# A causal mask moved from TensorE matmuls into the VectorE pass that takes the row maximum

## The diff under test

The 4 mask matmuls of a step go. A 128 x 256 float32 mask lies in SBUF: zeros in the left half, the lower triangle of zeros and -1e30 above it in the right half. DVE adds it to the scores of one head and one row tile (128 or 256 columns), multiplies by -1, writes that to `probs` and takes the minimum along the row in one instruction; there are 8 of them in a step where there were 4 maxima. ACT reads `probs` in SBUF in place of the scores in PSUM and writes it in place, one head at a time. PE starts the next scores when DVE has read the last ones, and no longer waits for ACT.

```diff
-                pool.affine_select(causal[:, :], causal[:, :], [[-1, P]], ALU.is_ge, MASKED, base=0, channel_multiplier=1)
+                pool.affine_select(mask[:, P:L], mask[:, P:L], [[-1, P]], ALU.is_ge, MASKED, base=0, channel_multiplier=1)
...
# ACT, step S
                         for j in range(4):
-                            act.wait_ge(s["max_ready"], 2 * (QUADS * b + g) + j // 2 + 1)
+                            act.wait_ge(s["max_ready"], 4 * (QUADS * b + g) + j + 1)
                             for t in range(T):
-                                last = act.activation(probs[:, j, S_COL[t]], S_ps[:, j, S_COL[t]], ACT.Exp, bias=negmax[:, t, j:j + 1])
+                                last = act.activation(probs[:, j, S_COL[t]], probs[:, j, S_COL[t]], ACT.Exp, scale=-1.0, bias=negmax[:, t, j:j + 1])
...
# DVE, step S
-                        dve.wait_ge(s["s_ready"], QUADS * b + g + 1)
-                        for j in (0, 2):
+                        stand(dve, s["s_ready"], QUADS * b + g + 1, s["stood"])
+                        for j in range(4):
                             for t in range(T):
-                                last = dve.tensor_reduce(negmax[:, t, j:j + 2], S_ps[:, j:j + 2, S_COL[t]], AX.X, ALU.max, negate=True)
+                                last = dve.tensor_tensor_reduce(probs[:, j, S_COL[t]], S_ps[:, j, S_COL[t]], mask[:, L - P * (t + 1):L], -1.0, -MASKED,
+                                                                ALU.add, ALU.min, negmax[:, t, j:j + 1])
                             last.then_inc(s["max_ready"], 1)
...
# PE, step S
-                            stand(pe, s["exp_done"], 4 * (QUADS * b + g), s["stood"])
+                            stand(pe, s["max_ready"], 4 * (QUADS * b + g), s["stood"])
...
-                                    pe.matmul(S_ps[:, j, S_COL[t]], a[0][h, g, t * P:(t + 1) * P], c[1][h, g, 0:P * (t + 1)],
-                                              start=t == 0 and n3 == 0, stop=False)
-                        for j in range(4):
-                            last = pe.matmul(S_ps[:, j, P:3 * P], identb[:, :], causal[:, :].unsqueeze(1).to_broadcast([P, 2, P]),
-                                             start=False, stop=True)
+                                    last = pe.matmul(S_ps[:, j, S_COL[t]], a[0][h, g, t * P:(t + 1) * P], c[1][h, g, 0:P * (t + 1)],
+                                                     start=t == 0 and n3 == 0, stop=t == 1 and n3 == 2)
```

More of the change, by code:

```diff
@@ L209, in self_attention @@
         ident = sb("a_ident", [P, P])
-        identb = sb("a_identb", [P, P], BF16)
-        causal = sb("a_causal", [P, P], BF16)
+        mask = sb("a_mask", [P, L])
         tables = sb("a_rope", [P, 2, 2, T, D1])
@@ L257, in _ @@
                 pool.memset(ident[:, :], 0.0).then_inc(made, 1)
-                pool.memset(identb[:, :], 0.0).then_inc(made, 1)
-                pool.memset(causal[:, :], 0.0).then_inc(made, 1)
+                pool.memset(mask[:, :], 0.0).then_inc(made, 1)
                 pool.memset(half[:, :], -0.5)
-                pool.wait_ge(made, 3)
+                pool.wait_ge(made, 2)
                 pool.affine_select(ident[:, :], ident[:, :], [[-1, P]], ALU.not_equal, 1.0, base=0, channel_multiplier=1)
-                pool.affine_select(identb[:, :], identb[:, :], [[-1, P]], ALU.not_equal, 1.0, base=0, channel_multiplier=1)
-                pool.affine_select(causal[:, :], causal[:, :], [[-1, P]], ALU.is_ge, MASKED, base=0, channel_multiplier=1)
+                pool.affine_select(mask[:, P:L], mask[:, P:L], [[-1, P]], ALU.is_ge, MASKED, base=0, channel_multiplier=1)
             @block.vector
```

## The computation

```python
def attn(x, ...):                      # B = 16, L = 256, 16 heads of 32
    xn = layernorm(x) * ln_gamma + ln_beta
    q, k, v = heads(xn @ Wq + bq), heads(xn @ Wk + bk), heads(xn @ Wv + bv)
    q, k = apply_rope(q), apply_rope(k)
    scores = einsum('bhid,bhjd->bhij', q, k) / sqrt(32)
    mask = tril(ones((L, L)))
    scores = scores * mask + (1 - mask) * -1e9
    probs = softmax(scores, axis=-1)
    out = einsum('bhij,bhjd->bhid', probs, v)
    return x + out @ Wo + bo
```

## The kernel as it stood

| | |
|---|---|
| median of 3 runs | 3625.39 us (3622.73 to 3627.3) |
| the profiled execution | 3627.64 us, span 3626.1 us |
| self attention, 62 to 840 us: PE busy | 756.73 of 778 us |
| the same stretch: DVE / ACT / POOL busy | 537.59 / 343.15 / 408.82 us |
| granted PE clock there | 0.99 |
| mask matmuls (L669) | 256, in 64 steps of 4 |
| row maxima (L536) | 256, in 64 steps of 4 |
| exponentials (L458) | 512, in 64 steps of 8 |

### One profiled run, no edit

The page is one execution under the profiler, slowest core; times in us unless marked ns, Lnnn a source line. Parts: engine busy times, 40 slices in busy tenths (PEclk is TensorE's granted clock), DMA queues, the critical chain, the costliest instruction groups (busy, mean ns, idle before and its releaser), DMA issues. The chain is left out here.

```text
span 3626.1 us, 70543 instructions
## 1 busy us (share of the span) xinstructions
PE 3439.2 (95%) x24247; PEld 3051.9 (84%) x24247; DVE 1780.4 (49%) x3006; ACT 1560.1 (43%) x3695; POOL 1246.0 (34%) x1751
## 2 busy tenths in 40 slices
PE   6999999995999999999999959999999999999998
PEld 5888888884888888888888859989998988988987
DVE  5676666765555555555555542332224343334241
ACT  2444444443555555555555542332224343334331
POOL 3545555552344444444444411121112121111111
PEclk8999999996999999999999979999999999999999
DMA  2010000003100110010100031321113332224221
GB/s 83 24 35 29 23 35 35 35 29 126 38 35 31 38 40 29 35 40 29 40 29 35 30 127 53 110 86 52 52 52 139 109 139 93 102 90 144 98 98 44
DMA packets 97818, 225.77 MB, mean 62 GB/s; under 512 B 7792, under 2 KB 8048, under 8 KB 97776
## 3 DMA queue, kind: packets, MB, share of 16 engines
q1 hardware_dynamic: 83952, 174.89, 13.5%
q0 software_dynamic: 13824, 50.34, 3.9%
HBM read 165.40 MB, written 59.80 MB: 62 GB/s over the span
## 5 line engine op out<-in xcount | busy, mean ns | idle before, releaser
L48 PE MATMUL e_H<-e_xh,e_w1h 128*128 128x256 f32 x2048 | 582.7, 285 | 25.4 <-DVE e_xl L1662 13.0
L1574 ACT ACTIVATE e_hf<-e_H,e_b1cur 128x256 f32<-128x256 f32 x512 | 214.5, 471 | 907.1 <-PE e_H L50 906.5
L50 PE MATMUL e_H<-e_xh,e_w1l 128*128 128x256 f32 x2048 | 582.4, 284 | 0.0
L49 PE MATMUL e_H<-e_xl,e_w1h 128*128 128x256 f32 x2048 | 582.3, 284 | 0.0
L1637 DVE TENSOR_TENSOR e_hl<-e_hf,e_hh 128x512 fp32r<-128x512 f32 x256 | 165.8, 689 | 838.3 <-ACT e_hh L1580 838.3
L48 PEld LDWEIGHTS e_H<-e_xh,e_w1h 128*128 128x128 f32 x2048 | 395.7, 193 | 33.3 <-issue 15.9
L48 PE MATMUL e_Y<-e_w2h,e_hh 128*128 128x512 f32 x1024 | 401.0, 392 | 2.9 <-DVE e_hl L1637 2.4
L49 PE MATMUL e_Y<-e_w2l,e_hh 128*128 128x512 f32 x1024 | 400.5, 391 | 0.0
L49 PEld LDWEIGHTS e_H<-e_xl,e_w1h 128*128 128x128 f32 x2048 | 395.7, 193 | 4.7
L50 PE MATMUL e_Y<-e_w2h,e_hl 128*128 128x512 f32 x1024 | 398.8, 389 | 0.0
L50 PEld LDWEIGHTS e_H<-e_xh,e_w1l 128*128 128x128 f32 x2048 | 395.6, 193 | 0.0
(11 more groups left out here) (219 smaller groups left out, 8544.3 us busy)
## 6 DMA issues: line engine op xcount, KB each, us to landing
e_raw<-in_L_ffn_W_dram SPq DMA_DIRECT2D x64, 1024.0 KB, 7.3
e_xraw<-x2T SPq DMA_DIRECT2D x32, 512.0 KB, 3.2
e_acc<-x POOLq DMA_DIRECT2D x32, 512.0 KB, 4.2
x<-e_acc POOLq DMA_DIRECT2D x32, 512.0 KB, 3.1
out_dram<-e_res POOLq DMA_DIRECT2D x32, 512.0 KB, 3.2
a_xs<-in_x_dram SPq DMA_DIRECT2D x17, 512.0 KB, 3.2
x<-c_acc SPq DMA_DIRECT2D x17, 512.0 KB, 2.8
x2T<-c_outT SPq DMA_DIRECT2D x17, 512.0 KB, 2.9
```

What stands on the lines that cost most here:

```text
L48: pe.matmul(out, sh, mh, start=first, stop=False)
L49: pe.matmul(out, sh, ml, start=False, stop=False)
L50: return pe.matmul(out, sl, mh, start=False, stop=last)
L1574: last = act.activation(hf[j][:, a, :], H_ps[2 * (c % 2) + j][:, a * L:(a + 1) * L], ACT.Gelu, bias=b1cur[:, FT * c + 2 * j + a:FT * c + 2 ...
```

## On the chip

Run time stayed within half a per cent, down by 0.37%.

The changed kernel takes 3610.35 us (median of 6 runs, 3608.39 to 3612.59) beside 3625.11 us before (6 runs, 3620.61 to 3627.3): a ratio of 0.9963, 95% interval 0.995 to 0.9975; the medians lie 14.8 us apart. Its profiled execution took 3611.05 us, with a span of 3609.5 us.

A forecast was written before the change was run, and what follows sets the result against it. The prediction took self attention to be bound by the order of PE's own instructions. 22 us saved on PE, less 1.4 us for the last element, left about 21 us: 3604 us, range 3595 to 3617 us.

The forecast's parts named there:

- PE's own list sets the stage's time, so what leaves it is time saved.: Self attention: PE busy 756.7 of 778 us; instructions leaving its list save time, DVE additions cost only where PE waits.
- 64 steps x 0.34 us = 22 us.: Score steps in self attention: removing four mask matmuls saves PE 0.34 us in each of 64 steps, 22 us.
- DVE's step grows from 1.95 to 2.8 us, and fits into 1.32 us of idle time at the fourth group.: Fourth group, before the value addition: eight passes replace four maxima, 0.9 us more for DVE, within 1.32 us idle.
- ACT's exponentials still end some 2 us ahead of their transposes.: Self attention: exponentials end some 2 us before PE's transposes of them, whether ACT reads PSUM or SBUF.
- 1.4 us off, because the next stage's weight load sets the end of the last element.: Last batch element: the next stage's weight load, issued at its beginning, sets the end, so 1.4 us is deducted.
- Slower, if the pass with its accumulated result costs DVE far more.: DVE at 5.5 us a step overruns the fourth group by about 2.2 us: about 3640 us; slower by over 0.2%, chance 0.09.

## Afterwards

### Why the prediction was right in direction and too large in size

The main cause of the measured outcome: PE runs its list almost without a gap in self attention, and each four mask matmuls, at the end of a score step (the matmuls of one group of heads), held it for 0.35 us. They are gone from 64 steps, four groups in each of 16 batch elements. Behind three of the four groups the 0.35 us reached the kernel's time, and behind the first group of an element they did not, as PE stood waiting for DVE there: in a batch element 1.08 us of 50.48 us were saved, in the whole stage 16.9 us by the traces, and 14.8 us of 3625.11 by the medians. The proof is in two runs. With the mask matmuls put back in all groups of the changed kernel it took 3626.67 us beside 3624.64 us for the kernel before, ratio 1.0002; and the kernel before with nothing but these matmuls left out, and so with no mask at all, took 3607.84 us, 16.8 us saved, with the same 49.40 us for an element as the changed kernel.

The prediction said 3604 us; measured were 3610.35 us, in its range of 3595 to 3617. Of about 21 us forecast, 14.8 us came. Point by point:

- *PE's own list sets the stage's time, so what leaves it is time saved.* Right behind three of four groups, and wrong behind the first. PE also waits once in an element for DVE's last q and k subtraction, 0.9 us before as after (12.7 and 12.6 us in 14 places). It cost nothing of the gain, as that DVE work starts from a value addition that itself waits for PE (0.98 us), and so came earlier with PE's list.
- *64 steps x 0.34 us = 22 us.* The size for one step was right, 0.34 to 0.35 us in three groups. The count was wrong, and this is the term that made the forecast too large. In the first group of an element PE starts the value products of the element before directly behind one projection matmul, and these need DVE's split of the last transposed probabilities into a high and a low part. In the changed kernel the split ends at 599.44 us and the value products' weight load begins at 599.50 us, after 0.33 us of idle time; only 0.04 us in place of 0.35 us were saved there. The kernel before showed it already: its split ended at 610.81 us and the same load began at 610.86 us. With the mask matmuls put back in the first group only, the kernel took 3610.11 us beside the changed kernel's 3610.35 us: they had been filling a wait. 15 first groups x 0.31 us are 4.7 us. The prediction had asked whether DVE would be late by the added work, and not whether PE would be early for work that DVE had not yet finished.
- *DVE's step grows from 1.95 to 2.8 us, and fits into 1.32 us of idle time at the fourth group.* It fits, and easier than predicted. The single passes came out as estimated, 418 and 284 ns, but consecutive ones overlap: they start 0.20 and 0.35 us after one another, so eight of them with their eight short reads of the result take 2.3 us (637.23 to 639.54 us). The prediction set a sum of durations beside an elapsed time; the four old maxima, 2.2 us by their mean durations of 681 and 418 ns, took 1.95 us for the same reason. The idle time at the fourth group only went from 1.32 to 0.98 us.
- *ACT's exponentials still end some 2 us ahead of their transposes.* Right: at the first group, the tightest, they end 2.8 us ahead (602.91 and 605.70 us). A step of eight takes 2.88 us from SBUF, started head by head, where it took 2.60 us from PSUM, and PE waited for them 0.4 us in all, against 0.3 us before.
- *1.4 us off, because the next stage's weight load sets the end of the last element.* Wrong. The load was issued 15.6 us earlier (818.1 and 802.5 us), but ACT's first copy of these weights began 16.7 us earlier (874.4 and 857.7 us), so the load was not what it waited for. The last element's three distances between score steps shrank by 1.12 us in all, where a whole element saves 1.08 us elsewhere. Only behind the last score step of all nothing was saved (33.30 and 33.26 us to that copy); why, no run shows.
- *Slower, if the pass with its accumulated result costs DVE far more.* Did not happen: its second instruction takes 81 ns, and DVE's busy time between 62 and 850 us rose by 24 us. PE waited for none of it in elements 2 to 13, which take the same 49.40 us with and without the new pass; for the whole kernel a price of some 2 us is not excluded.

The sum by what was measured: between the first and the last score step stand the mask matmuls of 63 steps. 63 x 0.35 = 22.1 us, less 4.7 us in 15 first groups and 0.7 us at two places of the first element where the traces show nothing saved, is 16.7 us; the traces show 16.9.

### What to carry to other kernels

When instructions leave the list of the engine that bounds a stage, the saving in one place need not be the saving in all. Go through the places one by one and ask what the next instruction behind each needs, and when that is finished. Where it comes from another engine that ends only just in time, the removed work was a filler and its removal brings a wait; the row of the producer's end beside the row of the consumer's start shows this ahead of any run (in the kernel before, the split's end at 610.81 us and the value products' weight load at 610.86 us). Work added to an engine off the path is priced by its start-to-start time and by the idle time before its next dated result, not by the sum of its durations.

### What the runs showed of the hardware that was not expected

In the changed kernel with the value projection moved ahead of the value products, which it otherwise runs interleaved with, PE was busy 7.24 of 7.30 us at a granted clock of 1.00, and then had 2.7 us at 0.51, about half of full speed. It was so in 6 of 14 elements; in the other 8 the same work ahead of the same transposes was followed by a clock of 1.00. With projection and value products interleaved, as in the changed kernel, the clock was 1.00 there in all 14, and the distances from the first score step of an element to the second were all within 10.85 and 10.92 us, where the exchange gave 10.60 or 11.25 us. So a full speed engine almost without a gap was taken down to the lower level, in one order of the instructions and not in the other, at equal work (one trace of each); what in the order does it no run here tells. The Trainium skill, "TensorE: Matmul & The Clock Gate", section "What's actually happening", says that the granted share is one half or all and nothing between, and the 0.51 and 1.00 here agree.

Identical stretches also differed between executions by a little: from the last score step to the end the profiled executions of the four further kernels took 2782.1 to 2783.3 us, and those of the kernel before and the changed one 2785.0 and 2785.1 us. Inside self attention the first element did too: its first two score steps stood 9.70 us apart in the kernel before, 9.39 us in the changed one, and 8.59 us in the changed one with all mask matmuls put back. Differences of 1 to 3 us between medians are therefore not read here as effects of an edit; the distances between score steps are.
